# The set-up of a two-layer recurrent kernel: bias b loaded as columns, first fillers in one block, three GRU banks opened one step later

## The chip, the cores and the metric

The kernel runs on one NeuronCore of a Trainium2 chip. The metric is device time in microseconds for one execution, from inputs in HBM to the output in HBM. The five engines are named as in the profile: PE (TensorE matmul) and PEld (its weight loads), DVE (VectorE), ACT (ScalarE), POOL (GpSimd) and SP (SyncE, which here only issues DMAs). A "q" behind an engine (ACTq, SPq) is its instruction queue.

## What is computed

Two recurrent layers with residual connections run over T = 32 time steps for N = 32 sequences with 128 features.

```python
# layer 0: LSTM, initial h = cond
xW = einsum('ntd,dg->ntg', x, Wx) + b
a = xw_t + prev_h @ Wh
i, f, o = sigmoid(a[:, 0:H]), sigmoid(a[:, H:2H]), sigmoid(a[:, 2H:3H]);  g = tanh(a[:, 3H:])
next_c = f * prev_c + i * g;   next_h = o * tanh(next_c)
x = x + hs
# layer 1: GRU, conditioned on cond, initial h = 0
vz, vr, vh = cond @ C_z + b_z, cond @ C_r + b_r, cond @ C + b_h
z = sigmoid(x_t @ W_z + h @ U_z + vz);  r = sigmoid(x_t @ W_r + h @ U_r + vr)
hh = tanh(x_t @ W + (r * h) @ U + vh);  h_new = (1 - z) * h + z * hh
out = x + hs
```

## The kernel before

Features stand on the 128 partitions and sequences on the free axis, so that one gate of one step is a 128x32 tile. A sigmoid is computed as a tanh with scale 0.25 or 0.5, with factors of 2 and 4 folded into the operands. All matrices are float32. `mm` and `mm_first` cut each product into two strips of 64 output partitions, and the profile shows each float32 strip as two MATMUL records, so that one float32 product is 4 rows in the count of an instruction group and one bfloat16 product is 2.

The order of work on each engine is written out by hand. `slot(t)` runs 34 times on PE, ACT, DVE and POOL: slot t holds LSTM step t and GRU step t - 2 (`LAG = 2`). Engines meet only by semaphores, and each engine takes its own list in order, so an instruction that waits holds up all that stands behind it on that engine. The x part of the LSTM gates is computed for groups of four steps (`lstm_x`), the x part of the GRU for pairs of steps (`gru_x`). PSUM banks are first opened by a product of zeros (`open_bank`, which counts up the semaphore `opened`), then filled with the bias by DVE or ACT ("seeded"), and the matmuls accumulate on top.

The set-up, lines 231 to 321 and 384 to 412, and on PE lines 548 to 570, goes as follows.

SP issues the loads in this order (lines 233 to 240): x0_rows (the x of the first four steps, shown in the profile as x_rows), Wx, Wh, the three matrices of gC, x_rows (the rest of x, 512 KB, semaphore `x_in`), the three matrices of gW. ACT issues b_rows and cond_rows. POOL makes the identity matrix, issues three bias rows gb_rows, computes two broadcast tiles of b (`b_ifg`, `b_o`, lines 259 to 261), and then issues the three matrices of gU (64 KB each).

PE opens three banks with zeros 512 columns wide (lines 549 to 551), runs two fillers (`keep_busy`, products of a bfloat16 zero tile with no use but to occupy the engine, 512 columns each), transposes b from 4 rows to 4 columns by a product with the identity (line 555), runs two more fillers, transposes x0 (line 558), one filler, transposes cond (line 561), and begins the gates of step 0 (line 568). DVE waits for the transposed b, copies it to b_cols (line 395) and from there seeds the gates of the first group with five instructions (lines 399 and 401); PE waits for all five (`first_seeded`, NG + 1) before line 568. ACT turns the transposed x0 into X2 and X4 (lines 316 and 317), for which PE waits too. `seed_lstm(1)` on ACT (line 359) waits for the four tiles of b by POOL (`b_ready`) and stands ahead of the gates of step 1 in ACT's list.

In slot 0 PE adds Wh times the start state, computes the conditioning products of the GRU (`gC`, line 592), opens the three GRU banks r_ps[0], hz_ps[0], r_ps[1] (lines 596 to 598), and computes the x part of steps 1 to 3 (line 603). In slot 1 it does the four recurrent products (`recurrent`, lines 609 to 615), waits for `x_in` and transposes the x of half of the remaining steps (`x_transpose(1)`, line 618). In slot 2 come the recurrent products (waiting for the state of step 1, `h_ready`), the first `gru_x`, the other half of x (`x_transpose(2)`) and more of `lstm_x`.

```python
            def keep_busy(n):
                for _ in range(n):
                    zeros(r_ps[1], BANK)
            def open_bank(bank_, cols=BANK):
                zeros(bank_, cols).then_inc(opened, 1)
```

Of the kernel before, what the change touches and what calls it, by code (L numbers as in the profile page):

```python
# [10 lines left out]
def lstm_then_gru_residual(nc, x, cond, Wx, Wh, b, W_z, U_z, C_z, b_z, W_r, U_r, C_r, b_r, W, U, C, b_h, out):  # L11
# [17 lines left out]
    N, T, D = x.shape  # L29
    P = 128  # L30
    BANK = 512
    assert D == P and Wx.shape[1] == 4 * P and T == 32 and 4 * N == P
    NG = 4
# [12 lines left out]
    with ctx:  # L46
        def sb(name, shape, dt=F32):
            return ctx.enter_context(nc.sbuf_tensor(name, shape, dt))
# [4 lines left out]
        def sem(name):  # L53
            return ctx.enter_context(nc.semaphore(name))
# [17 lines left out]
        gU = sb("gU", [P, 3, P])  # L72
        gU_r_neg = sb("gU_r_neg", [P, P])
        gU_half = sb("gU_half", [P, P])
        b_rows = sb("b_rows", [NG, P])
        gb_rows = sb("gb_rows", [3, P])
        gb = sb("gb", [P, 3])
        V_r = sb("V_r", [P, 2, N])
# [29 lines left out]
        xT_ps = [r_ps[0], hz_ps[1], y_ps]  # L108
        V_COLS = P
        GB_COLS = 2 * N  # L110
        b_ps = hz_ps[1]


        x0_in = sem("x0_in")
# [17 lines left out]
        x4_ready = sem("x4_ready")  # L132
        x2_ready = sem("x2_ready")
        x2_late = sem("x2_late")
        b_ps_ready = sem("b_ps_ready")
        b_cols_ready = sem("b_cols_ready")
        condT_ps_ready = sem("condT_ps_ready")
        condT_ready = sem("condT_ready")
        first_seeded = sem("first_seeded")
# [110 lines left out]
        @block.gpsimd  # L250
        def _(pool):
            nc.gpsimd.memset(ident[:, :], 0.0).then_inc(ident_zero, 1)
            pool.wait_ge(ident_zero, 1)
            nc.gpsimd.affine_select(out=ident[:, :], in_=ident[:, :], compare_op=ALU.not_equal, fill=1.0,
                                    base=0, pattern=[[-1, P]], channel_multiplier=1).then_inc(ident_ready, 1)
            for j, w in enumerate((b_r, b_z, b_h)):
                pool.dma_start(gb_rows[j:j + 1, :], w.rearrange("(a d) -> a d", a=1)).then_inc(gb_in, 16)
            pool.wait_ge(b_cols_ready, 1)
            for g in range(NG):
                nc.gpsimd.tensor_scalar(b_o[:, :, :] if g == O else b_ifg[:, :, IFG.index(g), :], b_over_group(g),  # L260
                                        gate_scale(g), None, ALU.mult).then_inc(b_ready, 1)
            for j, w in enumerate((U_r, U_z, U)):
                pool.dma_start(gU[:, j, :], w).then_inc(gu_in, 16)

            def slot(t):
                if t % 2 == 0 and 2 <= t <= T:

                    p = t // 2 - 1
                    pool.wait_ge(h_ready, 2 * p + 2)
                    if p == 0:  # L270
                        pool.wait_ge(x2_ready, 1)
                    if p in X2_FIRST_USE:
                        pool.wait_ge(x2_late, X2_FIRST_USE[p])
                    if p >= 2:


                        pool.wait_ge(hh_pre, 2 * p - 3)
                        pool.wait_ge(yx_done, p // 2)
                    c = 2 * p % TG * N
                    nc.gpsimd.tensor_tensor(X1[:, c:c + 2 * N], X2[:, p * 2 * N:(p + 1) * 2 * N],  # L280
                                            H[:, c:c + 2 * N], ALU.add).then_inc(x1_ready, 1)

            run_slots(slot)
# [1 line left out]

        @block.scalar
        def _(act):
            act.dma_start(b_rows[:, :], b.rearrange("(g d) -> g d", g=NG)).then_inc(b_in, 16)
            act.dma_start(cond_rows[:, :], cond).then_inc(cond_in, 16)
            act.wait_ge(warm_zero, 1)  # L290

# [91 lines left out]
        def _(dve):  # L383
# [7 lines left out]
            nc.vector.memset(g_cols(-1), 0.0).then_inc(g_ready, 1)  # L391


            dve.wait_ge(b_ps_ready, 1)
            nc.vector.tensor_copy(b_cols[:, :], b_ps[:, 0:NG]).then_inc(b_cols_ready, 1)
            dve.wait_ge(b_cols_ready, 1)
            dve.wait_ge(opened, 3)
            for g in range(NG):
                nc.vector.tensor_scalar(gate_cols(0, g), b_over_group(g), gate_scale(g), None,
# [92 lines left out]
        def _(pe):  # L492
# [7 lines left out]
            def mm_first(out_, lhsT, rhs, stop=True):  # L500

                for c in range(0, P, STRIP):
                    last = nc.tensor.matmul(out_[c:c + STRIP], lhsT[:, c:c + STRIP], rhs, start=True, stop=stop,  # L503
                                            skip_group_check=True)
                return last
# [25 lines left out]
# [3 lines that stand above are left out]
# [9 lines left out]
            def open_bank(bank_, cols=BANK):  # L543


                zeros(bank_, cols).then_inc(opened, 1)
# [2 lines left out]
            open_bank(lstm_ps[0])  # L549
            open_bank(lstm_ps[1])  # L550
            open_bank(o_ps)
            keep_busy(2)
            pe.wait_ge(b_in, 16)
            pe.wait_ge(ident_ready, 1)
            mm_first(b_ps[:, 0:NG], b_rows[:, :], ident[0:NG, 0:NG]).then_inc(b_ps_ready, 1)
            keep_busy(2)
            pe.wait_ge(x0_in, 16)
            mm_first(xT_ps[0][:, 0:P], x0_rows[:, :], ident[:, :]).then_inc(xT_ready, 1)
            keep_busy(1)
            pe.wait_ge(cond_in, 16)  # L560
            mm_first(cond_ps[:, 0:N], cond_rows[:, :], ident[0:N, 0:N]).then_inc(condT_ps_ready, 1)
            pe.wait_ge(first_seeded, NG + 1)
# [15 lines left out]
            def slot(t):  # L578
                k, s_ = t // TG, t % TG
                g = t - LAG  # L580
                if t == 0:

                    for gate in IFG:
                        last = mm(gate_cols(0, gate)[:, 0, :], Wh_sb[:, gate * P:(gate + 1) * P],
                                  condT4[:, :] if gate == 3 else condT2[:, :])
                    last.then_inc(lstm_pre, 1)
                    mm(gate_cols(0, O)[:, 0, :], Wh_sb[:, O * P:(O + 1) * P], condT2[:, :]).then_inc(o_pre, 1)

                    pe.wait_ge(gc_in, 48)
                    pe.wait_ge(condT_ready, 3)  # L590
                    for j in range(3):
                        (mm_first if j == 0 else mm)(cond_ps[:, V_COLS + j * N:V_COLS + (j + 1) * N], gC[:, j, :],
                                                     condT[:, :])
                    pe.wait_ge(gb_in, 48)
                    mm(cond_ps[:, GB_COLS:GB_COLS + 4], gb_rows[:, :], ident[0:3, 0:4]).then_inc(v_ps_ready, 1)
                    open_bank(r_ps[0], 2 * N)
                    open_bank(hz_ps[0], 4 * N)
                    open_bank(r_ps[1], 2 * N)
                    pe.wait_ge(gates_ready, 1)
                    for gate in (*IFG, O):  # L600
                        if gate == O:
                            pe.wait_ge(o_ready, 1)
                        mm(gate_cols(0, gate)[:, 1:TG, :], Wx_sb[:, gate * P:(gate + 1) * P],
                           (X2 if gate < 3 else X4)[:, N:TG * N])
                elif t < T:
                    if t == 1:
                        pe.wait_ge(wh_ready, 1)

                    pe.wait_ge(h_ready, t)
                    for gate in IFG:  # L610
                        last = recurrent(t, gate)
                    last.then_inc(lstm_pre, 1)
                    if s_ == 0 and k + 1 < Q:
                        pe.wait_ge(o_seeded, k)
                    recurrent(t, O).then_inc(o_pre, 1)
                if t == 1:
                    pe.wait_ge(x_in, 16)
                    x_transpose(1)

# [99 lines left out]
```

## Time and profile before

| what | us |
|---|---|
| median of 3 runs | 80.03 |
| the three runs | 80.03, 77.06, 80.43 |
| the profiled execution's own time | 76.89 |
| its span, first to last instruction | 74.7 |
| PE busy in the span | 65.7 |
| DVE busy | 45.7 |
| ACT busy | 44.0 |

The span leaves out some 2.2 us around the instructions of the profiled execution. Times in the rows below are microseconds from the start of the span. PE is modelled as busy from the start of one matmul to its end with matmuls overlapping, so 88% of the span as busy PE does not mean that the array is full. The duration of a single matmul holds its way through the array; how long a stream of them takes is read from the distance between their starts.

### The profile page before, as it was taken

The page shows a single profiled execution, that of the slowest core. Times are in us where ns is not written, and L with a number is a line of the kernel's source. Part 1 is how long each engine was busy: PE and PEld are TensorE (multiplying, and loading weights), DVE is VectorE, ACT ScalarE, POOL GpSimd, SP SyncE. Part 2 cuts the span into 40 slices and gives each one's busy share as a digit, 9 for nine tenths or more (in the row PEclk, how much of TensorE's full clock was granted, in tenths as well). Part 3 has the DMA queues.
Part 4 walks back from the last instruction along what each step waited for, and adds up shares of the span by engine and source line. Part 5 has one row for each costly group of instructions (what it writes and reads, how often), then busy time and mean ns, then how long its engine had stood idle before and what let it go on. Part 6 is the DMA issues. An engine that isn't in the chain of part 4 may idle for free.

```text
span 74.7 us, 3732 instructions
## 1 busy us (share of the span) xinstructions
PE 65.7 (88%) x1500; PEld 55.4 (74%) x1500; DVE 45.7 (61%) x253; ACT 44.0 (59%) x243; POOL 11.3 (15%) x32
## 2 busy tenths in 40 slices
PE   5989989979997999799979997999799979797820
PEld 2349889778896989698969897989698967754410
DVE  1072767776676667666766676667676767573410
ACT  1643443975696669666966696669666666652300
POOL 4789210101010101010101010101010101010000
PEclk9999999999999999999999999999999999999995
DMA  0699500000000000000000000100000001000101
GB/s 1 166 300 314 151 0 0 9 0 9 9 0 18 25 0 0 20 24 0 9 18 17 9 0 16 33 4 9 13 22 9 0 11 33 0 0 9 35 0 35
DMA packets 2748, 2.48 MB, mean 33 GB/s; under 512 B 344, under 2 KB 2300, under 8 KB 2732
## 3 DMA queue, kind: packets, MB, share of 16 engines
q1 hardware_dynamic: 2484, 2.03, 8.9%
q8 instruction: 12, 0.20, 1.1%
q0 software_dynamic: 192, 0.20, 0.9%
q14 instruction: 4, 0.03, 0.1%
q10 hardware_dynamic: 56, 0.02, 0.1%
HBM read 1.72 MB, written 0.52 MB: 30 GB/s over the span
## 4 chain that ended last, share of the span: by engine, by line
PE 80%; ACT 7%; DVE 6%; issue 3%
PE lstm_ps L496 25%; PE hz_ps L496 21%; PE r_ps L496 15%; PE o_ps L496 7%; DVE RH L386 4%; PE y_ps L503 3%; PE y_ps L496 3%; ACT tr L336 3%; PE r_ps L503 3%; PE lstm_ps L503 1%; DVE vu L386 1%; ACT gates L328 1%; ACT hh L355 1%; PE o_ps L503 1%; PE hz_ps L503 1%
## 5 line engine op out<-in xcount | busy, mean ns | idle before, releaser
L280 POOL TENSOR_TENSOR X<-X,H 128x64 f32<-128x64 f32 x16 | 5.1, 320 | 54.0 <-PE hz_ps L496 31.0
L496 PE MATMUL hz_ps<-RH,gU_half 128*64 128x32 f32 x124 | 9.6, 230 | 4.2 <-DVE RH L386 3.7
L496 PE MATMUL lstm_ps<-H,Wh_sb 128*64 128x32 f32 x248 | 12.9, 225 | 0.3 <-DVE H L386 0.3
L496 PEld LDWEIGHTS hz_ps<-RH,gU_half 128*64 128x64 f32 x124 | 6.5, 135 | 8.7 <-DVE RH L386 7.2
L386 DVE SCALAR_TENSOR_TENSOR Pz<-tz,hh 128x32 f32<-128x32 f32 x32 | 6.2, 193 | 10.5 <-ACT hh L355 10.2
L355 ACT ACTIVATE hh<-hz_ps 128x32 f32<-128x32 f32 x32 | 6.3, 198 | 9.7 <-PE hz_ps L496 9.0
L328 ACT ACTIVATE gates<-lstm_ps 128x96 f32<-128x96 f32 x32 | 8.0, 251 | 6.2 <-PE lstm_ps L496 6.2
L386 DVE SCALAR_TENSOR_TENSOR vu<-gates 128x64 f32<-128x64 f32 x32 | 7.2, 225 | 5.4 <-ACT gates L328 3.9
L496 PEld LDWEIGHTS lstm_ps<-H,Wh_sb 128*64 128x64 f32 x248 | 9.8, 136 | 0.8 <-DVE H L386 0.5
L496 PE MATMUL hz_ps<-G,gU 128*64 128x32 f32 x124 | 9.6, 228 | 0.0
L336 ACT ACTIVATE tr<-r_ps 128x32 f32<-128x32 f32 x31 | 6.1, 198 | 5.6 <-PE r_ps L496 5.1
L496 PE MATMUL r_ps<-Pz,gU 128*64 128x32 f32 x124 | 9.2, 221 | 0.0
L496 PE MATMUL lstm_ps<-H,Wh_g 128*64 128x32 f32 x124 | 9.0, 223 | 0.0
L496 PE MATMUL o_ps<-H,Wh_sb 128*64 128x32 f32 x124 | 9.0, 223 | 0.0
L496 PE MATMUL r_ps<-An,gU_r_neg 128*64 128x32 f32 x120 | 8.9, 227 | 0.0
L344 ACT ACTIVATE th<-gates 128x32 f32<-128x32 f32 x32 | 7.2, 226 | 1.4 <-DVE gates L386 1.3
L496 PEld LDWEIGHTS r_ps<-Pz,gU 128*64 128x64 f32 x124 | 6.6, 136 | 1.2 <-DVE Pz L386 0.5
L386 DVE SCALAR_TENSOR_TENSOR RH<-tr,G 128x32 f32<-128x32 f32 x31 | 5.9, 189 | 2.2 <-ACT tr L336 1.0
L496 PE MATMUL lstm_ps<-X,Wx_sb 128*64 128x128 f32 (+2 forms) x80 | 7.0, 266 | 0.2 <-ACT X L317 0.2
L386 DVE SCALAR_TENSOR_TENSOR H<-gate_o,th 128x32 f32<-128x32 f32 x32 | 6.2, 193 | 1.2 <-ACT th L344 0.9
L496 PEld LDWEIGHTS hz_ps<-G,gU 128*64 128x64 f32 x124 | 6.6, 136 | 0.4
L496 PE MATMUL hz_ps<-X,gW 128*64 128x64 f32 x128 | 6.8, 222 | 0.0
(94 smaller groups left out, 136.0 us busy)
## 6 DMA issues: line engine op xcount, KB each, us to landing
x_rows<-in_x_dram SPq DMA_DIRECT2D x1, 512.0 KB, 4.3
out_dram<-y_rows SPq DMA_DIRECT2D x8, 64.0 KB
Wx_sb<-in_L_cond_Wx_dram SPq DMA_DIRECT2D x1, 256.0 KB, 2.9
Wh_sb<-in_L_cond_Wh_dram SPq DMA_DIRECT2D x1, 256.0 KB, 3.4
x_rows<-in_x_dram SPq DMA_DIRECT2D x1, 64.0 KB
gC<-in_L_cond_C_r_dram SPq DMA_DIRECT2D x1, 64.0 KB, 3.0
gC<-in_L_cond_C_z_dram SPq DMA_DIRECT2D x1, 64.0 KB, 2.8
gC<-in_L_cond_C_dram SPq DMA_DIRECT2D x1, 64.0 KB, 2.7
```

The lines of the kernel that those rows point to most:

```text
L280: nc.gpsimd.tensor_tensor(X1[:, c:c + 2 * N], X2[:, p * 2 * N:(p + 1) * 2 * N], H[:, c:c + 2 * N], ALU.add).then_inc(x1_ready, 1)
L328: nc.scalar.activation(gates[:, t % 2, 0:L], lstm_ps[t // TG % 2][:, t % TG * L:(t % TG + 1) * L], ACT.Tanh, scale=0.25).then_inc(gates_re ...
L336: nc.scalar.activation(tr[:, g % 2, :], r_cols(g), ACT.Tanh, scale=0.25).then_inc(r_ready, 1)
L344: nc.scalar.activation(th[:, t % 2, :], gates[:, (t + 1) % 2, L:L + N], ACT.Tanh, scale=0.5).then_inc(th_ready, 1)
L355: nc.scalar.activation(hh[:, g % 2, :], hh_cols(g), ACT.Tanh, scale=0.5).then_inc(hh_ready, 1)
L386: return nc.vector.scalar_tensor_tensor(out=out_, in0=in0, scalar=scalar, in1=in1, op0=op0, op1=op1)
L496: last = nc.tensor.matmul(out_[c:c + STRIP], lhsT[:, c:c + STRIP], rhs, start=False, stop=False, skip_group_check=True)
L503: last = nc.tensor.matmul(out_[c:c + STRIP], lhsT[:, c:c + STRIP], rhs, start=True, stop=stop, skip_group_check=True)
```

## The change

b is loaded straight into b_cols, one partition per feature and four values of four bytes on each, by a DMA whose source is strided; the product that transposed it, its PSUM tile, DVE's copy and two semaphores go. DVE and POOL wait for that DMA itself. On POOL the three loads of gU move ahead of the four tiles of b and behind the wait for b. On PE the four fillers that stood around b's transposition become one block ahead of x0's, one filler behind x0's becomes two, and the three GRU banks are opened behind the recurrent products of step 1 instead of ahead of the x products in slot 0.

```diff
@@ pool
-            pool.wait_ge(b_cols_ready, 1)
+            pool.wait_ge(b_in, 16)
+            for j, w in enumerate((U_r, U_z, U)):
+                pool.dma_start(gU[:, j, :], w).then_inc(gu_in, 16)
             for g in range(NG):
                 nc.gpsimd.tensor_scalar(b_o[:, :, :] if g == O else b_ifg[:, :, IFG.index(g), :], b_over_group(g),
                                         gate_scale(g), None, ALU.mult).then_inc(b_ready, 1)
-            for j, w in enumerate((U_r, U_z, U)):
-                pool.dma_start(gU[:, j, :], w).then_inc(gu_in, 16)
@@ act
-            act.dma_start(b_rows[:, :], b.rearrange("(g d) -> g d", g=NG)).then_inc(b_in, 16)
+            act.dma_start(b_cols[:, :], b.rearrange("(g d) -> d g", g=NG),
+                          allow_slow_non_contiguous=True).then_inc(b_in, 16)
@@ dve
-            dve.wait_ge(b_ps_ready, 1)
-            nc.vector.tensor_copy(b_cols[:, :], b_ps[:, 0:NG]).then_inc(b_cols_ready, 1)
-            dve.wait_ge(b_cols_ready, 1)
+            dve.wait_ge(b_in, 16)
             dve.wait_ge(opened, 3)
@@ pe
             open_bank(o_ps)
+            keep_busy(4)
+            pe.wait_ge(x0_in, 16)
+            pe.wait_ge(ident_ready, 1)
+            mm_first(xT_ps[0][:, 0:P], x0_rows[:, :], ident[:, :]).then_inc(xT_ready, 1)
             keep_busy(2)
-            pe.wait_ge(b_in, 16)
-            pe.wait_ge(ident_ready, 1)
-            mm_first(b_ps[:, 0:NG], b_rows[:, :], ident[0:NG, 0:NG]).then_inc(b_ps_ready, 1)
-            keep_busy(2)
-            pe.wait_ge(x0_in, 16)
-            mm_first(xT_ps[0][:, 0:P], x0_rows[:, :], ident[:, :]).then_inc(xT_ready, 1)
-            keep_busy(1)
             pe.wait_ge(cond_in, 16)
@@ pe, slot(0)
-                    open_bank(r_ps[0], 2 * N)
-                    open_bank(hz_ps[0], 4 * N)
-                    open_bank(r_ps[1], 2 * N)
                     pe.wait_ge(gates_ready, 1)
@@ pe, slot(1)
                 if t == 1:
+                    open_bank(r_ps[0], 2 * N)
+                    open_bank(hz_ps[0], 4 * N)
+                    open_bank(r_ps[1], 2 * N)
                     pe.wait_ge(x_in, 16)
                     x_transpose(1)
```

The matmuls of PE at the start of the program, with the semaphores that each waits for, stand like this before (busy is the zero tile of the fillers, x_rows here the tile x0_rows):

```order
L503 MATMUL lstm_ps<-busy 64x512 [waits busy_zero]
L503 MATMUL lstm_ps<-busy 64x512 x3
L503 MATMUL o_ps<-busy 64x512 x2
L503 MATMUL r_ps<-busy 64x512 x4
L503 MATMUL hz_ps<-ident,b_rows 64x4 [waits ident_ready,b_in]
L503 MATMUL hz_ps<-ident,b_rows 64x4
L503 MATMUL r_ps<-busy 64x512 x4
L503 MATMUL r_ps<-ident,x_rows 64x128 [waits x0_in]
L503 MATMUL r_ps<-ident,x_rows 64x128
L503 MATMUL r_ps<-busy 64x512 x2
L503 MATMUL y_ps<-ident,cond_rows 64x32 [waits cond_in]
```

In the changed kernel the same place of PE's list reads:

```order
L498 MATMUL lstm_ps<-busy 64x512 [waits busy_zero]
L498 MATMUL lstm_ps<-busy 64x512 x3
L498 MATMUL o_ps<-busy 64x512 x2
L498 MATMUL r_ps<-busy 64x512 x8
L498 MATMUL r_ps<-ident,x_rows 64x128 [waits ident_ready,x0_in]
L498 MATMUL r_ps<-ident,x_rows 64x128
L498 MATMUL r_ps<-busy 64x512 x4
L498 MATMUL y_ps<-ident,cond_rows 64x32 [waits cond_in]
```

The product for b is gone, seven pairs of strips of 512 columns stand in a row ahead of x0, and two pairs instead of one between x0 and cond.

On PE in slots 0 and 1, from the last conditioning product on, before:

```order
L496 MATMUL y_ps<-ident,gb_rows 64x4 [waits gb_in]
L496 MATMUL y_ps<-ident,gb_rows 64x4
L503 MATMUL r_ps<-busy 64x64 x2
L503 MATMUL hz_ps<-busy 64x128 x2
L503 MATMUL r_ps<-busy 64x64 x2
L496 MATMUL lstm_ps<-X,Wx_sb 64x3x32 [waits gates_ready]
...
L496 MATMUL lstm_ps<-H,Wh_sb 64x32 [waits h_ready,wh_ready]
...
L496 MATMUL o_ps<-H,Wh_sb 64x32 x2
L503 MATMUL hz_ps<-ident,x_rows 64x128 [waits x_in]
```

And in the changed kernel:

```order
L491 MATMUL y_ps<-ident,gb_rows 64x4 [waits gb_in]
L491 MATMUL y_ps<-ident,gb_rows 64x4
L491 MATMUL lstm_ps<-X,Wx_sb 64x3x32 [waits gates_ready]
...
L491 MATMUL lstm_ps<-H,Wh_sb 64x32 [waits h_ready,wh_ready]
...
L491 MATMUL o_ps<-H,Wh_sb 64x32 x2
L498 MATMUL r_ps<-busy 64x64 x2
L498 MATMUL hz_ps<-busy 64x128 x2
L498 MATMUL r_ps<-busy 64x64 x2
L498 MATMUL hz_ps<-ident,x_rows 64x128 [waits x_in]
```

The three openings now stand behind the recurrent products of step 1 and directly ahead of the wait for the rest of x.

POOL's list from the last bias row to the first residual sum, before:

```order
L257 DMA gb_rows<-in_L_cond_b_dram 1x16x8
L260 TENSOR_SCALAR b_ifg<-b_cols 128x4x32 [waits b_cols_ready]
L260 TENSOR_SCALAR b_ifg<-b_cols 128x4x32
L260 TENSOR_SCALAR b_o<-b_cols 128x128
L260 TENSOR_SCALAR b_ifg<-b_cols 128x4x32
L263 DMA gU<-in_L_cond_U_r_dram 128x128
```

And in the changed kernel:

```order
L253 DMA gb_rows<-in_L_cond_b_dram 1x16x8
L256 DMA gU<-in_L_cond_U_r_dram 128x128 [waits b_in]
L256 DMA gU<-in_L_cond_U_z_dram 128x128
L256 DMA gU<-in_L_cond_U_dram 128x128
L258 TENSOR_SCALAR b_ifg<-b_cols 128x4x32 x2
L258 TENSOR_SCALAR b_o<-b_cols 128x128
```

The three loads of gU are now issued before the tiles of b are computed, as soon as b has landed.

## Rows read from the trace of the kernel before

**Rows 1.** The page: the chain that ended last, shares of the span by engine.

```profile
PE 80%; ACT 7%; DVE 6%; issue 3%
```

**Rows 2.** Timeline of PE, 0.5 to 10 us: start, length, line, instruction, idle before.

```profile
0.92 1.06 PE L503 MATMUL lstm_ps<-busy 128*64 128x512 bf16 x4 [0.92 <-DVE busy L388]
1.77 0.63 PE L503 MATMUL o_ps<-busy 128*64 128x512 bf16 x2
...
3.19 0.38 PE L503 MATMUL hz_ps<-ident,b_rows 4*64 4x4 f32 x4
3.50 1.05 PE L503 MATMUL r_ps<-busy 128*64 128x512 bf16 x4
4.35 0.41 PE L503 MATMUL r_ps<-ident,x_rows 128*64 128x128 f32 x4
4.60 0.38 PE L503 MATMUL r_ps<-busy 128*64 128x512 bf16 x2
...
5.41 0.42 PE L496 MATMUL lstm_ps<-X,Wx_sb 128*64 128x32 f32 x8 [0.19 <-ACT X L317]
...
8.29 1.09 PE L503 MATMUL hz_ps<-ident,x_rows 128*64 128x128 f32 x16
9.67 0.43 PE L496 MATMUL lstm_ps<-H,Wh_sb 128*64 128x32 f32 x8 [0.29 <-DVE H L386]
```

**Rows 3.** Groups by line and form: 512-column fillers at start and end; mean ns of one.

```profile
L503 PE MATMUL lstm_ps<-busy 128*64 128x512 bf16 x4 | 1.1, 634 | 0.9 <-DVE busy L388 0.9
...
L496 PE MATMUL lstm_ps<-busy 128*64 128x512 bf16 x12 | 1.9, 382 | 0.0
```

**Rows 4.** Timeline of all engines, 0 to 6 us.

```profile
0.73 0.55 ACTq L288 DMA_DIRECT2D b_rows<-in_L_cond_b_dram  x1
...
3.81 0.49 DVE L399 TENSOR_SCALAR lstm_ps<-b_cols 128x128 f32<-128x128 f32 x2
3.88 1.04 POOL L260 TENSOR_SCALAR b_ifg<-b_cols 128x128 f32<-128x128 f32 x2 [0.54 <-DVE b_cols L395]
3.90 0.43 SPq L238 DMA_DIRECT2D x_rows<-in_x_dram  x1
3.93 0.23 PEld L503 LDWEIGHTS r_ps<-ident,x_rows 128*64 128x64 f32 x2 [0.24 <-DMA x_rows<-in_x_dram]
...
4.60 0.28 DVE L401 TENSOR_SCALAR o_ps<-b_cols 128x128 f32<-128x128 f32 x1
...
4.82 0.28 ACT L316 ACTIVATE X<-r_ps 128x128 f32<-128x128 f32 x1 [1.65 <-PE r_ps L503]
```

**Rows 5.** Timeline of all engines, 6 to 19 us.

```profile
6.17 0.61 POOL L263 DMA_DIRECT2D gU<-in_L_cond_U_r_dram  x1
...
7.36 0.47 ACT L296 COPY lstm_ps<-b_ifg 128x384 f32<-128x384 f32 x1
...
8.40 0.25 ACT L328 ACTIVATE gates<-lstm_ps 128x96 f32<-128x96 f32 x1 [0.57 <-PE lstm_ps L496]
```

**Rows 6.** DMA issues: KB each, median us from issue to landing.

```profile
x_rows<-in_x_dram SPq DMA_DIRECT2D x1, 512.0 KB, 4.3
...
gU<-in_L_cond_U_r_dram POOLq DMA_DIRECT2D x1, 64.0 KB, 2.5
...
cond_rows<-in_cond_dram ACTq DMA_DIRECT2D x1, 16.0 KB, 2.7
```

**Rows 7.** Windows: busy us of each engine, then PEclk, DMA share, GB/s.

```profile
4.00:5.00 1.00, 1.00 (x14) 0.50 (x10) 1.00 (x6) 0.18 (x2) 1.00 (x3) 1.00 0.94 311
6.00:7.00 1.00, 1.00 (x35) 0.96 (x31) 0.23 (x2) 0.34 (x2) 0.94 (x3) 1.00 0.95 349
```

**Rows 8.** The chain that ended last, 0 to 13 us: start, length, what.

```profile
7.09 0.15 PE r_ps L503 x2
...
7.33 0.52 PE lstm_ps L496 x12
...
10.74 0.88 PE y_ps L503 x16
```

## Prediction before the run

> **What bounds the kernel now.** Read the chain that ended last first: PE holds 80% of it [rows 1], so a change of the set-up counts only where it moves PE's own list or what PE waits for in the first slots. The page's chain does not say how fast PE ran, so the timeline of PE comes next [rows 2]. The reader is to see there that seven of the set-up's fillers cost twice what they need. The first two pairs of 512 columns start at 0.92 and the third at 1.77, which is 0.43 us a pair, and 512 columns in 0.43 us is the 1.2 GHz level. From 3.50 to 4.35 there are two more pairs at the same 0.43. Then x0 begins at 4.35, and from 4.60 on things are quicker: the one filler behind x0 takes 0.38 where its like took 0.63. The groups by form say it again: a filler lasts 634 ns on average at the start and 382 ns at the end of the program, a difference of 0.25 us for the same columns [rows 3]. So in this execution the clock rose to 2.4 GHz at about 4.4 us. The windows print a granted clock of 1.00 from 4 us on [rows 7], and that agrees from there. Before it rose, PE had run fillers from 0.92, with one weak stretch: five pairs at 0.43 end at 3.07, and until 3.50 only the tiny products for b stand there [rows 2].
>
> The times of the three runs, 77.06, 80.03 and 80.43, against 76.89 for the profiled execution, are the second thing to see: something is worth 3.0 to 3.4 us from run to run. What in this trace could scatter by so much? Work out a clock that rises only after slot 2. One filler more at the lower level costs 0.21 us. The x products of steps 1 to 3 take 0.52 for three gates [rows 8] and would take up to 0.52 more. Each transposition of 16 rows takes 0.88 [rows 8] and would take 0.88 more, twice. That makes 2.5 us at most from these rows alone, and other wide products of slots 0 to 2 add to it. It is the only thing here of the right size. I therefore read 77.06 as a run with an early rise, like the profiled one, and 80.03 and 80.43 as runs with a late one. This is an inference: no trace of a run at 80 is before me.
>
> **The change, part by part, for an execution with an early rise.** The sum is made against 76.89, the profiled execution's own time, which is 3.1 us under the median of 80.03 and close to the quickest run.
>
> Fillers and x0. Seven pairs at 0.43 from 0.92 end at 3.93. x0 had landed at 3.93, by PEld's wait [rows 4]. So x0's transposition starts at about 3.95 instead of 4.35. If the clock still rises at 4.4, x0 itself runs at the lower level: 0.43 instead of the 0.25 between 4.35 and 4.60 [rows 2], which gives back 0.18. ACT's X2 and the first real product at 5.41 then come 0.40 - 0.18 = 0.22 earlier. I take 0.17, as the block and x0's landing meet without a margin. The second filler behind x0 costs 0.21 on PE but lies beside ACT's two conversions of 0.28 from 4.82 on [rows 4], so it costs nothing while cond is transposed before those end.
>
> b. The product for b and DVE's copy go. Neither was on the path: DVE's five seeds run from 3.81 to 4.88 [rows 4], which is 1.07 us, and the product that needs them starts at 5.41. What is late next is the load itself. No row shows a load in pieces of four bytes. From below: as four rows b was there when PE asked for it at 3.19 [rows 2]. From above: the largest load takes 4.3 us from issue to landing [rows 6], from 0.73 that is 5.0. The nearest row is cond on the same queue, 2.7 us [rows 6], so 3.4, and that is the value I take. The seeds are then done by 4.6, in time for 5.24. At 5.0 they end at 6.1, and the first product comes 0.7 later than before.
>
> The Trainium skill (DMA: Bandwidth & Descriptors, Rules for kernel authors) says that a strided last dimension becomes one descriptor for each element, and advises a contiguous one. By that rule b becomes 512 pieces instead of 4 rows, the landing moves towards 5.0 and the sum towards 78.0.
>
> POOL. The three gU issues, 0.61 each [rows 5], now come first: 1.8 us behind b at 3.4. Its four tiles take from 3.88 to 6.17, 2.3 us. So the tiles are ready at 7.5. ACT needs them for seed_lstm(1), 0.47 long, which stood at 7.36 ahead of the gates of step 1 at 8.40 [rows 5]. Those gates are wanted at 7.99 (below), so the seed must start by 7.5. It just fits. Each 0.1 us that b is later than 3.4 costs 0.1 here. With b at 5.0 the tiles are ready at 9.1, the gates at 9.5, which is 1.1 later than before: 78.0.
>
> The three GRU banks. They take PE from 7.09 to 7.33 [rows 8], 0.24 us of an unbroken chain. Behind step 1's products they lie ahead of a wait instead: PE stands idle for 0.29 before 9.67 [rows 2]. So the gates of step 1 come 0.17 + 0.24 = 0.41 earlier, at 7.99, and the recurrent products of step 2 could start at 9.26.
>
> x_in. The rest of x, issued at 3.90 [rows 4], lands 4.3 later, at 8.2 [rows 6], and its transposition stood at 8.29 [rows 2]. It would now want to start at 8.29 - 0.41 + 0.24 = 8.12. But gU's 192 KB, issued from 6.17 on before and landing 2.5 later [rows 5, 6], behind x_in, are now issued from 3.4 on and travel in the stretch where the DMA engines are 94 and 95% busy at 311 and 349 GB/s [rows 7]. 192 KB at 311 GB/s are 0.63 us. x_in is later by 0 (if b holds gU back, or gU fits into gaps) to 0.63. I take 0.4, as part of gU travelled beside x before too. The transposition then runs from 8.6, takes 0.88 and frees PE at 9.52. Against 9.67 a gain of 0.15 is left of the 0.41. At 0.63 it is a loss of 0.1. From there on the steps are the same list.
>
> Sum: 76.89 - 0.17 - 0.24 + 0.26 = 76.7. With x_in unmoved 76.5, with x_in at its worst 77.0, with b at 5.0 78.0. The set-up edits are thus worth little by themselves.
>
> **What decides the median is how often the clock rises early.** Before, PE's stretch of wide fillers was cut at 3.06 for b. Now it is unbroken from 0.92 to the end of x0, and 0.43 us of lower-level fillers more follow. In the trace the clock rose in the very stretch that the change makes denser. I think it likelier than not that most runs now see the early rise.
>
> The Trainium skill (TensorE: Matmul & The Clock Gate, Part 1) says that the array starts at the lower rate, that activity releases it, and that the same kernel gets it at different points from run to run. By that rule the scatter stays, with more runs near 76.7, or as many as now near 79.9.
>
> **The rivals.** First: the clock rises as seldom as before. For it speaks that the rise came in the profiled execution in spite of the cut, so the cut need not be what hinders, and that the block ends at 3.93, just as x0 lands: with a later x0 there is a new cut in place of the old. Against it speaks the longer dense stretch. Time: 80.03 - 0.15 = 79.9.
>
> Second: b lands at 5.0 and the clock rises early, 78.0. For it the number of pieces, against it that b is first on its queue and only 2 KB.
>
> Third, slower: b's pieces hold the DMA engines, and b lands later than any load in the trace, with the cut at x0 keeping the clock low. The first product then waits for the seeds. In a late-rise run it starts at about 5.41 + 0.25 = 5.66, and the time passes 81.6 from 1.6 later, when b lands at 7.26 - 1.07 = 6.2, or 5.5 us after its issue against the 4.3 of the largest load. At 6.6 it is 82.0. Against it: x0 was issued at the same time on another queue, and nothing in the trace took so long.
>
> **How the numbers follow.** Forecast 76.7: 0.46. First rival, 79.9: 0.38. Second, 78.0: 0.06. Third, 82.0: 0.10. Against the median of 80.03 a change of 2%, about what a measurement of this kernel can tell from no change, begins below 78.4 and above 81.6. So the forecast and the second rival are faster, 0.52; the first is the same, 0.38; the third is slower, 0.10. The forecast's own range is 76.4 to 77.4. The range for 8 in 10 has to reach over the first rival: 76.0 to 80.1.
>
> **What would show it.** Right: pairs of fillers without a break up to 3.9, x0 at about 3.95, the filler duration falling from 0.63 to 0.38 near 4.4, PE's first real product near 5.24, the openings in front of the transposition, and that one waiting for x_in until about 8.6. If the time falls to 77 in all runs, the clock was the cause. Wrong: DVE waiting for b beyond 4.1, ACT waiting for b's tiles ahead of step 1's gates, or runs that still scatter between 77 and 80 with the median above.

## The result, and the profile after

The changed kernel takes 78.04 us in the median of 10 runs (77.57 to 80.72), the kernel before beside it 79.94 (10 runs, 77.02 to 80.43). The ratio, changed over before, is 1.0115 [1.0064, 1.0165]; it compares only the runs near each kernel's quickest, so those in which the clock rose late (and single others, like 78.74) are out of it on both sides. So the median fell by 2.4%, because 1 run of 10 lies at about 80 instead of 7 of 10, while the low runs, those below 79.2 us, are 1.2% slower than the low runs before. Three more executions of the changed kernel are on record beside the ten, at 77.8, 77.98 and 80.69. The forecast was 76.7 and faster. The time lies in the range, which was made wide enough to reach over the first rival too; the gain in a run with an early clock, on which the sum was made, did not come.

The profiled execution after took 77.8 us, span 75.6. Its page, chain that ended last by engine, and the DMA queues:

```profile
q10 hardware_dynamic: 576, 0.02, 0.4%
...
PE 69%; DMA 7%; ACT 6%; DVE 5%; SPq 4%; issue 3%
```

PE held 80% of the chain [rows 1]; now a DMA and the queue that issued it stand in it. The chain from 0 to 12 us names the transfer:

```profile
3.92 5.47 DMA x_rows<-in_x_dram
9.39 0.04 issue
9.44 1.09 PE hz_ps L498 x16
```

DMA issues of the same execution (KB, median us from issue to landing):

```profile
x_rows<-in_x_dram SPq DMA_DIRECT2D x1, 512.0 KB, 5.5
...
gU<-in_L_cond_U_r_dram POOLq DMA_DIRECT2D x1, 64.0 KB, 3.4
...
b_cols<-in_L_cond_b_dram ACTq DMA_DIRECT2D x1, 2.0 KB, 2.4
```

x_in took 4.3 [rows 6] and now takes 5.5. b took 2.4; the queue q10, which carries b and cond, shows 576 packets where the page of before has 56. The timeline of all engines, 0 to 11 us:

```profile
2.20 1.92 PE L498 MATMUL r_ps<-busy 128*64 128x512 bf16 x8
...
3.11 0.49 DVE L394 TENSOR_SCALAR lstm_ps<-b_cols 128x128 f32<-128x128 f32 x2 [2.11 <-DMA b_cols<-in_L_cond_b_dram]
...
4.07 0.70 PE L498 MATMUL r_ps<-ident,x_rows 128*64 128x128 f32 x4
...
4.55 1.07 PE L498 MATMUL r_ps<-busy 128*64 128x512 bf16 x4
...
4.81 0.28 ACT L313 ACTIVATE X<-r_ps 128x128 f32<-128x128 f32 x1 [1.57 <-PE r_ps L498]
...
5.55 0.43 PE L498 MATMUL y_ps<-ident,cond_rows 32*64 32x32 f32 x4
...
5.90 0.64 PE L491 MATMUL lstm_ps<-X,Wx_sb 128*64 128x32 f32 x8
...
6.35 0.30 PE L491 MATMUL o_ps<-X,Wx_sb 128*64 128x32 f32 x4
...
6.70 0.53 POOL L258 TENSOR_SCALAR b_ifg<-b_cols 128x128 f32<-128x128 f32 x1
...
7.17 0.25 ACT L325 ACTIVATE gates<-lstm_ps 128x96 f32<-128x96 f32 x1 [0.79 <-PE lstm_ps L491]
...
8.07 0.47 ACT L293 COPY lstm_ps<-b_ifg 128x384 f32<-128x384 f32 x1
...
8.20 0.19 DVE L383 SCALAR_TENSOR_TENSOR H<-gate_o,th 128x32 f32<-128x32 f32 x1 [0.30 <-ACT th L341]
...
8.54 0.42 PE L491 MATMUL lstm_ps<-H,Wh_sb 128*64 128x32 f32 x8
...
9.12 0.25 ACT L325 ACTIVATE gates<-lstm_ps 128x96 f32<-128x96 f32 x1 [0.57 <-PE lstm_ps L491]
...
10.39 0.42 PE L491 MATMUL lstm_ps<-H,Wh_sb 128*64 128x32 f32 x8
```

Read the clock off the lengths. x0 takes 0.70 here and 0.41 before [rows 2], the four products of the two fillers behind it take 1.07, as the very first four do [rows 2], and the x products of step 0 start with 0.64 where before had 0.42 [rows 2]. Only the o gate at 6.35 is quick. So the clock rose at about 6.3 us in this execution, against 4.4 before.

Four rows of before that the prediction did not use are wanted beside these, from its timeline around the state of step 0.

```profile
6.45 0.25 ACT L328 ACTIVATE gates<-lstm_ps 128x96 f32<-128x96 f32 x1 [0.83 <-PE lstm_ps L496]
...
7.17 0.69 PE L496 MATMUL lstm_ps<-X,Wx_sb 128*64 128x96 f32 x12
...
7.48 0.19 DVE L386 SCALAR_TENSOR_TENSOR H<-gate_o,th 128x32 f32<-128x32 f32 x1 [0.29 <-ACT th L344]
...
7.85 0.39 PE L496 MATMUL lstm_ps<-H,Wh_sb 128*64 128x32 f32 x8
```

With these the difference can be split link by link. The table gives each profiled execution's own time and the starts, in us, of x0 on PE, of ACT's X, of the first real product, of the gates of steps 0 and 1, of the transposition of x_in, and of the recurrent products of step 2 (e5, e14, e15 and e16 are the changed kernel profiled again; e17 is described below):

| execution | own time | x0 | X | first product | gates 0 | gates 1 | x_in's transposition | step 2 |
|---|---|---|---|---|---|---|---|---|
| before | 76.89 | 4.35 | 4.82 | 5.41 | 6.45 | 8.40 | 8.29 | 9.67 |
| after | 77.80 | 4.07 | 4.81 | 5.90 | 7.17 | 9.12 | 9.44 | 10.39 |
| e5 | 77.30 | 4.58 | 5.06 | 5.65 | 6.70 | 8.67 | 8.85 | 9.95 |
| e14 | 78.39 | 4.17 | 4.66 | 5.24 | 6.77 | 8.84 | 10.13 | 11.06 |
| e15 | 77.95 | 4.59 | 5.33 | 6.28 | 7.33 | 9.28 | 9.29 | 10.56 |
| e16 | 77.74 | 4.24 | 4.98 | 5.95 | 7.01 | 8.95 | 9.45 | 10.38 |
| e17 | 77.23 | 4.56 | 5.26 | 5.85 | 6.90 | 8.84 | 8.85 | 10.12 |

From before to after: x0 -0.28; x0 to X +0.27 (0.74 against 0.47, the lower level); X to the first product +0.50 (1.09 against 0.59: two fillers and cond at the lower level); that product to the gates of step 0 +0.23 (lower level); gates 0 to gates 1 nothing (1.95 both times, although the openings are gone from there); gates 1 to step 2 nothing (1.27 both times). The sum is +0.72, which is 10.39 against 9.67. What follows step 2's start is 65.0 us before and 65.2 after, and between 65.0 and 65.4 in every other trace but one (e12, 66.7).

### The profile page after: what moved, and what is told of

The parts are those of the page before. It is cut to its first block, busy times and chain, and to the rows that moved or that the text cites. A ratio compares the mean times of both kernels' runs of the same rounds, so it can differ in the third digit from the quotient of the medians.

```text
span 75.6 us, 3727 instructions
## 1 busy us (share of the span) xinstructions
PE 66.7 (88%) x1498; PEld 55.7 (74%) x1498; DVE 45.9 (61%) x252; ACT 44.0 (58%) x243; POOL 11.2 (15%) x32
## 4 chain that ended last, share of the span: by engine, by line
PE 69%; DMA 7%; ACT 6%; DVE 5%; SPq 4%; issue 3%
PE lstm_ps L491 21%; PE hz_ps L491 21%; PE r_ps L491 14%; DMA x_rows<-in_x_dram 7%; PE o_ps L491 6%; DVE RH L383 3%; PE y_ps L498 3%; ACT tr L333 3%; PE y_ps L491 3%; SPq L233 2%; PE hz_ps L498 2%; ACT hh L352 1%; SPq L229 1%; DVE vu L383 1%; ACT gates L325 1%
```

## The experiments

They ran in five groups (e1 to e4, e5 to e8, e9 to e12, e13 to e16, e17 and e18), each beside runs of the kernel before on the same chip. A run above 79.2 us is counted as late, since its clock rose late wherever such a run has a trace; none lies between 78.74 and 79.44. The ratio is to the kernel before in the same group, made as in the section on the result.

| kernel | late | mean of the others | median | ratio [95%] |
|---|---|---|---|---|
| changed | 1 of 10 | 78.06 | 78.04 | 1.0115 [1.0064, 1.0165] |
| e1 | 1 of 6 | 77.24 | 77.29 | 1.0008 [0.9977, 1.004] |
| e2 | 2 of 6 | 77.68 | 77.99 | 1.0065 [0.9996, 1.0135] |
| e3 | 2 of 6 | 77.36 | 77.51 | 1.0024 [0.9982, 1.0066] |
| e4 | 3 of 6 | 77.14 | 78.64 | 0.9996 [0.9955, 1.0036] |
| e5 | 2 of 6 | 77.78 | 78.06 | 1.012 [1.0045, 1.0195] |
| e6 | 3 of 13 | 77.40 | 77.41 | 1.0047 [1.0014, 1.0079] |
| e7 | 2 of 12 | 77.63 | 77.54 | 1.0064 [1.0031, 1.0097] |
| e8 | 4 of 12 | 77.37 | 77.47 | 1.0041 [1.0007, 1.0075] |
| e9 | 8 of 12 | 77.08 | 79.73 | 0.9999 [0.9969, 1.003] |
| e10 | 1 of 12 | 77.27 | 77.27 | 1.002 [0.9995, 1.0046] |
| e11 | 0 of 12 | 77.51 | 77.52 | 1.0048 [1.0007, 1.009] |
| e12 | 6 of 6 | | 82.31 | |
| e13 | 0 of 6 | 78.05 | 77.94 | 1.0101 [1.0067, 1.0135] |
| e17 | 0 of 12 | 77.34 | 77.32 | 1.0032 [1.0004, 1.006] |
| e18 | 0 of 6 | 77.48 | 77.53 | 1.0059 [1.0037, 1.0081] |

**e1: b as columns and nothing else.** From the changed kernel, gU goes back behind POOL's tiles, the openings back to slot 0, and one filler stands behind x0. Of its edit only the filler's line is shown.

```diff
...
-            keep_busy(2)
+            keep_busy(1)
...
```

> The kernel before with one part of the change: b comes as columns, so that b's product falls out between the fillers and the four of them stand in one block; one filler behind x0, the GRU banks in slot 0 and gU behind b's tiles as before. Theory G (the loads of gU ahead of the rest of x hold the new kernel up): the rest of x lands near 8.2 as before, and the fastest runs are 76.8 to 77.1, as the kernel before. Rival B (b's 512 pieces delay the loads behind them): the rest of x lands near 9.4 here already, and the fastest runs are 77.5. Theory C (the block of fillers sets how often the clock rises early): fewer runs at 80 than the 7 in 10 of the kernel before. Its rival: as many.

The median falls to 77.29 and the low runs stand level with before's. So the low runs lose nothing by b's pieces, and x_in took 4.0, so no delay of it by them shows there. 1 late run of 6 against 6 of 11 of before beside it points at the unbroken block, which comes with b as columns, but is too few runs to show it alone; the counts of all series are taken together further down. Its profiled execution was a late one, at 80.77, and shows what the prediction could only infer. Timeline of PE, and the window of 8 to 12 us (busy of PE, PEld, DVE, ACT, POOL, then PEclk, DMA share, GB/s):

```profile
4.94 0.70 PE L498 MATMUL r_ps<-ident,x_rows 128*64 128x128 f32 x4 [0.82 <-DMA x_rows<-in_x_dram]
...
11.52 1.96 PE L498 MATMUL hz_ps<-ident,x_rows 128*64 128x128 f32 x16
13.26 0.57 PE L491 MATMUL lstm_ps<-H,Wh_sb 128*64 128x32 f32 x8
13.65 0.29 PE L491 MATMUL lstm_ps<-H,Wh_g 128*64 128x32 f32 x4
```

```profile
8.00:12.00 4.00, 4.00 (x66) 3.92 (x66) 1.55 (x8) 1.43 (x6) 0.00 (x0) 1.00 0.11 31
```

The transposition of 16 rows takes 1.96 against 1.09 [rows 2], and only at about 13.7 do lengths fall. The window prints a granted clock of 1.00 there all the same. Here the lengths are the evidence, that column is not. The late executions traced of e3 and e6 (80.60 and 79.93) have transpositions of 1.88 and 1.96 too. No late execution of the kernel before was traced. The block ended at 4.1 and PE stood idle for 0.82 before x0, which landed a microsecond later than in the execution of [rows 4].

**e2: e1 with the second filler behind x0** (shown against e1).

```diff
-            keep_busy(1)
+            keep_busy(2)
```

> As e1, and the second filler behind x0; the GRU banks in slot 0 and gU behind b's tiles as before. Theory G: the rest of x near 8.2. Theory C: fewer runs at 80 than in e1, at most 2 in 10; where the clock rises at 6.4 as in the profile of the new kernel, the second filler costs 0.43 us, so 77.4 for those. Its rival (the second filler changes nothing in the scatter): the same share as e1.

77.68 against 77.24 in the low runs: dearer by 0.44, but the intervals overlap.

**e3: the changed kernel with gU behind the tiles.**

```diff
-            for j, w in enumerate((U_r, U_z, U)):
-                pool.dma_start(gU[:, j, :], w).then_inc(gu_in, 16)
             for g in range(NG):
...
+            for j, w in enumerate((U_r, U_z, U)):
+                pool.dma_start(gU[:, j, :], w).then_inc(gu_in, 16)
```

> The new kernel with gU's three loads moved back behind b's tiles on POOL, all else as changed. Theory G: the rest of x lands near 8.2 instead of 9.4, the fastest runs are 76.6 to 76.9 (0.7 to 1.0 us under the 77.57 of the new kernel), the median 0.3 to 0.7 us under the 78.04. Rival B: the rest of x stays near 9.4 and the time at 78.0.

77.36 in the low runs, against 78.06 with gU ahead. That points at the place of gU, though the two intervals just touch; not all of the low runs' loss is gone, and the expected sum of the parts was not reached.

**e4: the kernel before with gU ahead of the tiles, alone.**

> The kernel before with only POOL's order changed: gU's three loads ahead of b's tiles, b still transposed by PE, fillers and banks as before. Theory G: the rest of x lands near 9.4 instead of 8.2, and runs with an early clock go from 77.1 to 77.6 or 77.8; the share of runs at 80 does not change. Rival B: the rest of x stays near 8.2 and early runs at 77.1.

Nothing in the low runs (77.14), and 3 of 6 late, as often as before. In its trace x_in took 5.0, and step 2 still began 1.28 behind the gates of step 1 (10.01 and 8.73; 1.27 before), so nothing was late for it. But gU is issued only at 4.08 here, since it waits for b's transposition, against 3.37 in the changed kernel. So e4 does not clear gU's place in the changed kernel. POOL's tiles, later by three issues, made ACT wait for 0.20 (timeline of ACT of e4):

```profile
7.99 0.48 ACT L296 COPY lstm_ps<-b_ifg 128x384 f32<-128x384 f32 x1 [0.20 <-POOL b_ifg L262]
```

**e5: the changed kernel again; e6: e3 with one filler behind x0; e7: the changed kernel with one filler; e8: gU issued by SP ahead of x_in, tiles early on POOL.** These cross the two suspects, and e8 takes the tiles' delay away while the bytes stay ahead of x_in. Of e8's edit the lines of SP are shown; POOL's issues of gU go.

```diff
+            for j, w in enumerate((U_r, U_z, U)):
+                sp.dma_start(gU[:, j, :], w).then_inc(gu_in, 16)
             sp.dma_start(x_rows[:, :], x_blocks).then_inc(x_in, 16)
...
```

> The changed kernel once more, beside the others on one chip. Early runs (the clock up before step 2) were 77.57 to 78.74 with 1 in 10 at 80.7; the same is expected: median 78.0, rest of x landing near 9.4. If the rest of x lands at 8.2 here with early runs still at 78.0, theory G (the loads of gU ahead of the rest of x) falls.

> The changed kernel with one filler behind x0 instead of two and gU behind b's tiles: b as columns, one block, banks in step 1. If the parts add up (e1 to e2: second filler +0.4; e2 to e3: banks -0.3): early runs 76.9, 0.3 under the kernel before; runs at 80 at most 2 in 6. If the second filler costs nothing, early runs as in e3, 77.1 to 77.6.

> The changed kernel with one filler behind x0 instead of two, gU ahead of b's tiles as changed. Theory G: early runs 77.5 to 77.7, 0.6 over e6, held by the rest of x landing near 9.4. Rival F (the second filler at the lower clock level is the whole loss): early runs as in e6.

> The changed kernel with gU's loads taken from POOL and issued by SP between gC and the rest of x, so that b's tiles come early on POOL as before but gU's 192 KB still go ahead of the rest of x. Theory G in its DMA form: the rest of x lands at 8.8 to 9.4 and early runs are 77.8 to 78.0, as changed. Rival P (what costs is POOL, whose tiles of b come 1.7 us later): early runs 77.4, as e3.

The changed kernel's loss came out again (1.012). By the means, one filler gives 77.63, gU behind 77.36, both 77.40: either edit alone takes much of the loss away, and the two don't add up to before's 77.03 beside them (e3 ran in the first group, beside 77.18). The differences among e3, e6, e7 and e8 are within their intervals. e8's tiles are early and its time is that of e3, but x_in was issued later there and took 3.8, so e8 doesn't tell delay of the tiles from bytes; the row at 8.07 above, 0.84 after POOL's last tile (6.70 + 0.53) and right behind ACT's `th`, does: the tiles were not waited for. e7's timeline of PE shows a wait that I had not thought of, for gC; the gates of step 1 come 2.55 behind those of step 0 there instead of 1.95, which is 0.60 lost:

```profile
7.48 0.31 PE L498 MATMUL y_ps<-condT,gC 128*64 128x32 f32 x4 [0.55 <-DMA gC<-in_L_cond_C_dram]
```

**e9: one filler behind x0, gU by SP last of all, behind gW; e10 and e11: the same with five and seven fillers ahead of x0; e12: the changed kernel with the gC products behind the x products of steps 1 to 3.** The lines are those of e10 on PE; e9 keeps the 4, e11 has 7.

```diff
-            keep_busy(4)
+            keep_busy(5)
...
-            keep_busy(2)
+            keep_busy(1)
```

> b as columns, four fillers in one block ahead of x0, one behind, banks in step 1, and gU's loads taken from POOL and issued by SP last, behind gW, so that they compete with nothing that is wanted before step 2. Theory G (loads ahead of gC and of the rest of x are what the changed kernel lost): gC near 6.4 and the rest of x near 7.9 to 8.3, early runs 76.9 to 77.2, one in five late. Rival (the landing times scatter by themselves): early runs 77.4 with single runs to 78, as e6.

> As e9 with five fillers ahead of x0, so that the block reaches to 4.35 instead of 3.93 and covers more of the scatter of x0's landing (4.0 to 5.1). Theory C (a longer block of wide fillers makes late rises rarer): fewer late runs than e9, one in ten; early runs as e9 or 0.2 slower. Its rival (no effect of the length): the late share of e9.

> As e9 with seven fillers ahead of x0, the block reaching to 5.2 at the lower level, behind every landing of x0 seen so far. Theory C: no late run at all; early runs 0.3 to 0.6 slower than e9, since x0 waits for the block where the clock rises late in it. Its rival: the late share of e9 stays, at 77.5 and 80.5.

> The changed kernel with one thing moved: the conditioning products, which wait for gC, and those of the bias rows stand behind the x products of steps 1 to 3 in PE's list instead of ahead of them. If the late landing of gC is what holds early runs of the changed kernel (as in the trace of e7, 0.55 us of waiting): early runs fall from 78.0 to 77.5. If the rest of x is what holds them: they stay at 77.8 to 78.1.

e9's low runs, four of them, are back at before's (0.9999), so nothing else of the change costs anything that shows in them. But 8 of its 12 runs are late, with the same block as e6 and e7. One filler more (e10) leaves 1 late of 12, three more (e11) none, in the same group and with no other edit; the two beyond e10 cost 0.24 in the low runs by the means. e12 was a failure: late in all six runs, 82.31. Its timeline of PE shows the lower level until about 16.7:

```profile
14.85 1.92 PE L498 MATMUL y_ps<-ident,x_rows 128*64 128x128 f32 x16
16.55 0.67 PE L491 MATMUL lstm_ps<-X,Wx_sb 128*64 128x128 f32 x8
17.05 0.39 PE L491 MATMUL o_ps<-X,Wx_sb 128*64 128x128 f32 x4
```

Its list on PE differs from the changed kernel's only behind 7.6 us, where an early rise would be long past. Why it has none is open. e9 and e12 ran on one chip in one group, where before was late in 12 of 29, no oftener than elsewhere, so the chip by itself does not explain them.

**e13: the changed kernel with seven fillers ahead; e14 to e16: three single executions of the changed kernel.** With seven ahead no run is late and the clock has risen before x0, so it can't be what slows e13. The single executions are to show which loss the changed kernel has in each.

> The changed kernel with seven fillers ahead of x0 instead of four, all else as changed (gU ahead of b's tiles, two behind x0). Theory R (the early runs of the changed kernel are slow because the clock rises only at 5.6 to 6.8 in many of them, where the kernel before would have risen at 13): with seven ahead the rise comes by 5.3, no late run, early runs as e11, 77.5. Theory G (gU ahead delays gC and the rest of x): no late run, but early runs 77.8 to 78.2, 0.4 over e11.

> The changed kernel, one look, for the moment at which the fillers get quicker, the landings of x0, gC and the rest of x, and the start of step 2's recurrent products. Theory R: in runs of 77.6 to 78.7 the clock rises after 5.5. Theory G: PE waits for gC or for the rest of x.

> The changed kernel, a second look. Theory R: in a run of 77.6 to 78.7 the clock rises after 5.5. Theory G: PE waits for gC or for the rest of x, whenever the clock rose.

> The changed kernel, a third look. Theory R: in a run of 77.6 to 78.7 the clock rises after 5.5. Theory G: PE waits for gC or for the rest of x, whenever the clock rose.

e13 keeps the loss: 78.05 against 77.51 of e11, both with seven ahead, both risen by 5.2. They differ in gU's place and in the second filler, but the first product comes 0.59 behind ACT's X in both, so the filler costs nothing there. Timeline of PE of e13, and of e11:

```profile
5.45 0.60 PE L498 MATMUL r_ps<-busy 128*64 128x512 bf16 x4
...
10.03 1.09 PE L498 MATMUL hz_ps<-ident,x_rows 128*64 128x128 f32 x16 [0.58 <-DMA x_rows<-in_x_dram]
10.96 0.38 PE L491 MATMUL lstm_ps<-H,Wh_sb 128*64 128x32 f32 x8
```

```profile
9.19 1.06 PE L498 MATMUL hz_ps<-ident,x_rows 128*64 128x128 f32 x15
10.43 0.43 PE L491 MATMUL lstm_ps<-H,Wh_sb 128*64 128x32 f32 x8 [0.17 <-DVE H L383]
```

In e13 step 2 comes straight behind a transposition that waited 0.58 for x_in; in e11 it waits for H, as before [rows 2]. Timeline of PE of e14, then of e15:

```profile
4.17 0.44 PE L498 MATMUL r_ps<-ident,x_rows 128*64 128x128 f32 x4
4.44 0.60 PE L498 MATMUL r_ps<-busy 128*64 128x512 bf16 x4
...
6.20 0.54 PE L491 MATMUL lstm_ps<-condT,Wh_sb 128*64 128x32 f32 x12 [0.29 <-DMA Wh_sb<-in_L_cond_Wh_dram]
...
10.13 1.09 PE L498 MATMUL hz_ps<-ident,x_rows 128*64 128x128 f32 x16 [1.10 <-DMA x_rows<-in_x_dram]
11.06 0.38 PE L491 MATMUL lstm_ps<-H,Wh_sb 128*64 128x32 f32 x8
```

```profile
4.59 0.70 PE L498 MATMUL r_ps<-ident,x_rows 128*64 128x128 f32 x4 [0.48 <-DMA x_rows<-in_x_dram]
5.07 1.04 PE L498 MATMUL r_ps<-busy 128*64 128x512 bf16 x4
...
9.32 1.06 PE L498 MATMUL hz_ps<-ident,x_rows 128*64 128x128 f32 x15
10.56 0.42 PE L491 MATMUL lstm_ps<-H,Wh_sb 128*64 128x32 f32 x8 [0.17 <-DVE H L383]
```

The two show different losses. In e14 the clock rose at about 4, the fillers behind x0 are quick, and x_in takes 6.2: it costs 0.95 (gates 1 to step 2 is 2.22 in the table, 1.27 before). A load that the sum did not have costs as well: PE waits 0.29 for Wh, which landed 4.1 after its issue, and the gates of step 0 come 1.53 behind the first product instead of 1.04. e9 waits 0.20 for Wh, with gU far behind, so this is not shown to come from gU. In e15 x_in is there in time, and the clock rises at about 6: X to the first product takes 0.95 against 0.59. e16 shows both (0.97, and a wait of 0.30 for x_in). e5 shows neither; there x0 alone started 0.23 later than before.

**e17: e10 again; e18: the same with six fillers ahead.**

> The kernel of e10 once more (b as columns, five fillers ahead of x0, one behind, banks in step 1, gU by SP behind gW), beside the kernel before on another chip. If e10's single late run in 12 and its 77.1 to 77.5 hold: median 77.3, at most 2 late in 12, against a median of the kernel before between 77.2 and 80. If the late share depends on the chip or the hour more than on the block: up to half late.

> As e17 with six fillers ahead of x0. Theory C (longer block, fewer late rises): none or one late in 12; early runs between e10 and e11, 77.2 to 77.6.

No run of either is late. e17 has a median of 77.32, against 79.82 of before beside it and 78.04 of the changed kernel in its own runs. It is the best version found, though it does not beat before's own low runs (1.0032 [1.0004, 1.006]); in e10's group, where before was late in 12 of 29, the medians are 77.27 and 77.34. Timeline of PE of e17:

```profile
2.20 2.35 PE L498 MATMUL r_ps<-busy 128*64 128x512 bf16 x10
4.56 0.66 PE L498 MATMUL r_ps<-ident,x_rows 128*64 128x128 f32 x4
5.04 0.39 PE L498 MATMUL r_ps<-busy 128*64 128x512 bf16 x2
...
5.85 0.42 PE L491 MATMUL lstm_ps<-X,Wx_sb 128*64 128x32 f32 x8 [0.19 <-ACT X L314]
...
8.27 0.43 PE L491 MATMUL lstm_ps<-H,Wh_sb 128*64 128x32 f32 x8
```

The first product waits for ACT's X again, as in [rows 2], and the gates of step 1 come 2.99 after it, the same 2.99 as before (8.40 - 5.41) though the openings are behind them.

## Why the prediction was wrong

**The clock as the cause of the scatter: right.** e1's execution at 80.77 ran at the lower level until 13.7, 3.9 us above the profiled one before, and every traced execution below 78.4 had risen by 6.3. The share of late runs did fall, as forecast: 52 of 107 before over the five sessions and the first ten runs (3 of 6 in e4, which keeps the break), 25 of 86 in the kernels with four fillers in one block (e9 among them, e12 apart; 26 of 89 with the three further executions of the changed kernel), 1 of 48 with five or more. The Trainium skill (TensorE: Matmul & The Clock Gate, Part 1) says that the same kernel gets the quick clock at different points from run to run; five traces of the changed kernel agree, with rises between about 3.6 and 6.3 us. That the length of the block alone decides is not shown: e6 and e9 have the same block and 3 of 13 against 8 of 12.

**"An execution with an early rise" was priced with a rise at 4.4: the step that failed first.** In those five traces the rise came at about 3.6, 4.0, 5.8, 6.0 and 6.3. The profiled execution (77.8) and e15 (77.95) are such middling rises, and they count among the low runs that the ratio compares.

**"The second filler costs nothing while cond is transposed before ACT's conversions end": wrong where the clock is low.** X to the first product takes 0.59 before, in e17 and in every trace of the table with a rise by 4.0 (e5, e14: 0.59, 0.58). With a later rise and two fillers it takes 1.09, 0.95 and 0.97 (after, e15, e16). So the term of 0 is 0.36 to 0.50 there, since two fillers and cond then end behind ACT's second conversion.

**x_in, taken at +0.4, at most +0.63: mis-sized.** Landing after issue, gU ahead on POOL's queue (after, e4, e5, e7, e12 to e16): 4.2 to 6.2, median 5.3. gU behind (before, e1 to e3, e6, e9 to e11, e17, e18): 3.7 to 5.4, median 4.05. That is +1.2, and the worst is 1.9 later than before's 4.3. Bytes over bandwidth were no upper bound. The sum has a slip besides: 8.6 + 0.88 is 9.48 and not 9.52, so the term would be +0.22. The prediction's condition, that b can hold gU back, fits the traces: gU issued by 3.44 went with 5.2 to 6.2 (after, e7, e12, e13, e14, e16), gU issued at 3.69 or later with 4.2 to 5.0 (e4, e5, e15). No run varied that alone, and 5.2 and 5.4 occur with gU behind (e6, e2). The Trainium skill (DMA: Bandwidth & Descriptors, Rules for kernel authors) says that spreading loads over the issuing engines brings no bandwidth, as all use the same 16 DMA engines and interleave. The traces agree in kind: with gU earlier on POOL's queue, x on SP's landed 1.2 later in the median. By the rows it cost time in three of the six traces of the changed list: 0.95 in e14, 0.16 in e16 and 0.44 in e13 (each the excess over 1.27 from gates 1 to step 2).

**The openings, -0.24 "of an unbroken chain": nothing.** The gates of step 1 follow those of step 0 after 1.95 before, 1.95 after, 1.94 in e17 and 1.95 in e15. PE does reach the x products sooner, by 0.16 and not 0.24 (0.56 behind the gates of step 0 instead of 0.72), but the recurrent products need H of step 0, and that starts 1.03 behind those gates in either kernel. Before, PE came to them 0.37 behind H's start, in the changed kernel 0.34: 0.03 is what the move gained. The chain named PE there because PE ended last by a little; H was close behind it, and the prediction had not asked what was late next.

**x0, -0.17: within its scatter.** Forecast at 3.95, x0 started between 4.07 (after) and 4.94 (e1) in the thirteen traces with four fillers ahead, against 4.35 before. The landing at 3.93 [rows 4], on which the term rested, was the earliest that a trace shows. Whether b's pieces, issued beside x0, hold it up is open: of the other traces only e4 has b in rows, and x0 started at 4.41 there.

**b and POOL: right.** b landed at 3.0 to 3.4 in all traces with columns, so DVE's seeds were off the path and the second and third rival fell; that the median lies at the second's 78.0 is not by its mechanism. The first fell with the late runs. POOL's tiles were ready at 7.23 (6.70 + 0.53) against 7.5 forecast, and ACT did not wait for them; in e5 they were ready at 7.59, 0.03 before ACT began with them.

**The sum.** Forecast -0.17 - 0.24 + 0.26 = -0.15; in the profiled execution -0.01 (x0 and its level, to X) + 0.50 + 0.23 + 0 + 0 = +0.72. The direction failed with the lower level between X and the gates; in e14 x_in alone would have turned it. What stays open: what sets the point of the rise in a single run, and why e9 and e12 are late so often.

## What to carry to other kernels

Where runs fall into two groups, ask what each edit does to each group: here one edit made late rises rarer and others slowed the runs with an early rise, and the median and the ratio point opposite ways. Work moved off a chain gains only up to the next thing that ends there, so look up that one's row before the gain is counted. A filler is free only at the clock at which its cover was measured, and a load that is moved ahead of one that the path waits for should be charged more than its bytes over the bandwidth (here 1.2 us in the median, where the bytes gave 0.63).

## What the runs showed of the hardware

One filler more ahead of x0 (0.43 us at the lower level), or up to three, went with a fall from 25 late runs of 86 to 1 of 48, in all five series (e10, e11, e13, e17, e18); where only that was edited, 8 of 12 late became 1 of 12 (e9, e10). The granted clock prints 1.00 over a stretch that the lengths show at the lower level (e1, 8 to 12 us: 1.96 for a transposition of 1.09). The same load from the same place in its queue, issued within 0.21 us of the same time, takes up to 2 us more or less from run to run: x_in of the changed kernel took 4.2, 4.7, 5.3, 5.5 and 6.2 in five executions.
